# A 17th value in each group of 16 of a channel tile, in a vision kernel on one core

## The diff under test

Each group of 16 values in `act_out`, `act_in` and the scratch gets a 17th that nothing reads, so that neighbouring pixels lie 68 bytes apart. A stored row grows from 512 to 544 values. `act_out` is set to zero once at the start. The last pass still writes and reads `act_out` in packed stretches of 512.

```diff
--- before.py
+++ after.py
@@ -31,6 +31,7 @@
 CH = 512
 MODE = 4 * C
 EPS = 1e-5
+STEP = 17
 
 
 def constants():
@@ -117,7 +118,7 @@
             return table[0:r, a:b]
 
 
-        act_d = nc.dram_tensor("act_scratch", (pairs, 4, C, 4, CH), F32).ap()
+        act_d = nc.dram_tensor("act_scratch", (pairs, 4, C, 4, 32 * STEP), F32).ap()
         x_d = nc.dram_tensor("spectrum_in", (NI, NY, 4 * C * NK), F32).ap()
         y_d = nc.dram_tensor("spectrum_out", (NI, 8 * NY, 8 * T26), F32).ap()
 
@@ -145,7 +146,7 @@
         fc2_bias = sb("fc2_bias", [128, 1])
         fc3_pad = sb("fc3_pad", [128, 32])
         fc3_bias = sb("fc3_bias", [128, 1])
-        act_in = [sb(f"act_in{p}", [128, PX]) for p in range(2)]
+        act_in = [sb(f"act_in{p}", [128, 128 * STEP]) for p in range(2)]
         z_in = [sb(f"z_in{p}", [4 * B24, 2 * 8 * T26]) for p in range(2)]
         v_sb = sb("v_sb", [116, 1024])
         zeros = sb("zeros", [128, CH])
@@ -158,7 +159,7 @@
         act_px = [sb(f"act_px{p}", [128, CH]) for p in range(2)]
         minus_half = sb("minus_half", [128, 16])
         unit = [sb(f"unit{p}", [128, CH]) for p in range(2)]
-        act_out = [sb(f"act_out{p}", [128, PX]) for p in range(2)]
+        act_out = [sb(f"act_out{p}", [128, 128 * STEP]) for p in range(2)]
         spread = sb("spread", [128, 1024])
         f1_sb = sb("f1_sb", [128, 32 * T26])
         f2_sb = [sb(f"f2_sb{p}", [112, 16 * T26]) for p in range(2)]
@@ -394,7 +395,7 @@
                 e.wait_ge(ut_ready, c + 1)
                 if k == 0:
                     at_least(e, st_a[q], 64 * stored)
-                e.activation(act_out[q][:, :].rearrange("p (q x j r) -> p j q r x", q=4, x=32, j=4)[:, k],
+                e.activation(act_out[q][:, :].rearrange("p (q x s) -> p q s x", q=4, x=32)[:, :, 4 * k:4 * k + 4],
                              ut[k % 2][:, :].rearrange("p (q r x) -> p q r x", q=4, r=4), ACT.Identity, bias=shift_col[:, 0:1],
                              scale=gain_col[:, 0:1]).then_inc(act_ready, 1)
 
@@ -467,7 +468,7 @@
                 e.wait_ge(act_ready, c + 1)
                 at_least(e, fx_done, c - 1)
                 e.transpose(act_px[k % 2][:, :].rearrange("p (q r x) -> p q r x", q=4, r=4),
-                            act_out[q][:, :].rearrange("p (q x j r) -> p j q r x", q=4, x=32, j=4)[:, k]).then_inc(px_ready, 1)
+                            act_out[q][:, :].rearrange("p (q x s) -> p q s x", q=4, x=32)[:, :, 4 * k:4 * k + 4]).then_inc(px_ready, 1)
 
             if back2:
                 normal(g0 - 6, 2)
@@ -517,7 +518,7 @@
 
                     e.wait_ge(y_s, 48 * (layer + 1))
                 at_least(e, unit_ready, g0 + j - 3)
-                taps = act_in[p][:, :].rearrange("p (x j r) -> p j r x", j=4, r=4)[:, j]
+                taps = act_in[p][:, :].rearrange("p (x s) -> p s x", s=STEP)[:, 4 * j:4 * j + 4]
                 rows = H[j][:, :].rearrange("p (q r c) -> p r q c", q=4, r=4)
                 for r in range(4):
                     e.matmul(rows[:, r], taps[:, r], conv_block[:, :], start=(r == 0), stop=False, skip_group_check=True)
@@ -1285,6 +1286,8 @@
             e.memset(zeros[:, :], 0.0)
             for p in range(2):
                 e.memset(square[p][:, :].rearrange("p (y c) -> p y c", c=C + 1)[:, :, C:C + 1], EPS)
+            for p in range(2):
+                e.memset(act_out[p][:, :], 0.0)
             e.memset(ones[:, :], 1.0).then_inc(set_up, 1)
             e.memset(minus_half[:, :], -0.5)
             e.wait_ge(param_in, 32)
```

## What the kernel has to compute

```python
h = layer_norm(x @ fc0_w + fc0_b, ln0_g, ln0_b)
h = jnp.transpose(h, (0, 3, 1, 2))
for i in range(LAYERS):
    x1 = spectral_conv(h, w1r[i] + 1j * w1i[i], w2r[i] + 1j * w2i[i])
    x2 = jnp.einsum('bchw,oc->bohw', h, conv_w[i]) + conv_b[i][None, :, None, None]
    h = layer_norm(jnp.transpose(x1 + x2, (0, 2, 3, 1)), ln_g[i], ln_b[i])
    if i < LAYERS - 1:
        h = gelu(h)
    h = jnp.transpose(h, (0, 3, 1, 2))
h = jnp.transpose(h, (0, 2, 3, 1))
h = gelu(h @ fc1_w + fc1_b)
h = gelu(h @ fc2_w + fc2_b)
h = h @ fc3_w + fc3_b
```

## The kernel as it stood

| | us |
|---|---|
| median of three runs | 7876.95 |
| the profiled execution, its time | 7885.14 |
| the profiled execution, its span | 7883.3 |
| PE busy in the span | 6990.0 |
| DVE busy | 4830.9 |
| ACT busy | 4532.2 |
| POOL busy | 3738.0 |

### Its profile

The page is one execution under the profiler, slowest core; times in us unless marked ns, Lnnn a source line. Parts: engine busy times, 40 slices in busy tenths (PEclk is TensorE's granted clock), DMA queues, the critical chain, the costliest instruction groups (busy, mean ns, idle before and its releaser), DMA issues. The chain is left out here.

```text
span 7883.3 us, 128935 instructions
## 1 busy us (share of the span) xinstructions
PE 6990.0 (89%) x38740; PEld 4436.7 (56%) x38740; DVE 4830.9 (61%) x7185; ACT 4532.2 (57%) x7617; POOL 3738.0 (47%) x1364
## 2 busy tenths in 40 slices
PE   7777799999899999899999899999999958888888
PEld 2322466776667767667666644444444435555555
DVE  7888667777567777567777433333333357777775
ACT  6766556666556666456666466666666634444443
POOL 7888457776367767267777144444444300000000
PEclk7888899999999999999999899999999968888888
DMA  3444456666556666556666511111111153222330
GB/s 84 96 95 97 144 149 151 150 152 148 175 140 151 152 149 147 180 141 151 147 148 151 165 44 44 44 44 44 45 50 44 32 130 70 69 69 69 82 84 8
DMA packets 716421, 834.98 MB, mean 106 GB/s; under 512 B 473033, under 2 KB 514121, under 8 KB 683465
## 3 DMA queue, kind: packets, MB, share of 16 engines
q1 hardware_dynamic: 716360, 834.23, 41.7%
HBM read 477.44 MB, written 356.58 MB: 106 GB/s over the span
## 5 line engine op out<-in xcount | busy, mean ns | idle before, releaser
L933 POOL TENSOR_TENSOR sb_rstd<-sb_var,sb_minus_half 128x16 f32<-128x16 f32 x1280 | 3681.0, 2899 | 2609.8 <-DVE sb_var L671 1285.8
L523 PE MATMUL H<-sb_conv_block,sb_act_in 128*128 128x128 f32 x6144 | 1476.9, 389 | 3.6 <-ACT sb_y_sb L1019 2.0
L523 PEld LDWEIGHTS H<-sb_conv_block,sb_act_in 128*128 128x128 f32 x6144 | 1384.6, 310 | 119.5 <-issue 115.4
L689 DVE STREAM_TRANSPOSE sb_act_px<-sb_act_out 128x512 f32<-128x512 f32 x768 | 778.1, 1032 | 331.0 <-ACT sb_act_out L612 331.0
L612 ACT ACTIVATE sb_act_out<-sb_ut,sb_shift_col,sb_gain_col 128x512 f32<-128x512 f32 x768 | 962.3, 1253 | 10.6 <-DVE sb_ut L684 10.6
L604 ACT ACTIVATE sb_square<-H 128x512 f32<-128x512 f32 x768 | 443.3, 603 | 822.9 <-PE H L530 822.9
L671 DVE TENSOR_REDUCE sb_var<-sb_square 128x16 f32<-128x528 f32 x768 | 531.3, 692 | 593.8 <-ACT sb_square L604 593.5
L2325 POOL TENSOR_TENSOR blk_pos<-blk_pos,blk_mag 128x260 f32<-128x260 f32 x32 | 23.4, 750 | 1318.1 <-ACT blk_mag L1983 1318.1
L884 DVE TENSOR_REDUCE sb_var<-sb_square 128x16 f32<-128x528 f32 x256 | 168.0, 698 | 727.3 <-ACT sb_square L835 727.3
L745 PEld LDWEIGHTS H<-sb_conv_block,sb_act_in 128*128 128x128 f32 x2048 | 465.8, 309 | 205.2 <-issue 198.2
L768 PE MATMUL M<-sb_dense,sb_fc_w 128*64 128x512 f32 x2048 | 525.9, 613 | 51.6 <-ACT sb_dense L842 46.5
(11 more groups left out here) (277 smaller groups left out, 11936.7 us busy)
## 6 DMA issues: line engine op xcount, KB each, us to landing
act_scratch<-sb_act_out SPq DMA_DIRECT2D x1024, 256.0 KB, 4.0
sb_act_in<-act_scratch SPq DMA_DIRECT2D x256, 1024.0 KB, 7.8
spectrum_in<-sb_f_sb SPq DMA_DIRECT2D x512, 78.0 KB, 3.5
sb_x_in<-spectrum_in SPq DMA_DIRECT2D x48, 832.0 KB, 4.3
spectrum_out<-sb_y_sb SPq DMA_DIRECT2D x48, 832.0 KB, 4.5
sb_z_in<-spectrum_out SPq DMA_DIRECT2D x512, 78.0 KB, 6.5
blk_rows_b<-scan_rows SPq DMA_DIRECT2D x128, 260.0 KB, 6.7
blk_rows_bb<-scan_rows SPq DMA_DIRECT2D x128, 260.0 KB, 7.7
```

The costliest lines, as they stand in the source:

```text
L523: e.matmul(rows[:, r], taps[:, r], conv_block[:, :], start=(r == 0), stop=False, skip_group_check=True)
L689: e.transpose(act_px[k % 2][:, :].rearrange("p (q r x) -> p q r x", q=4, r=4), act_out[q][:, :].rearrange("p (q x j r) -> p j q r x", q=4, ...
L933: e.tensor_tensor(rstd[j][:, :], var[j][:, :], minus_half[:, :], ALU.pow).then_inc(rstd_ready, 1)
```

## Expected

TensorE was taken to set the pace in middle passes, with POOL's powers as the floor behind it. 7,877 - 500 (middle) - 135 (last) - 40 (first) + 6 (clearing) gave about 7,210 us, range 7,090 to 7,400.

## Timing with the edit

About level: a run takes 0.39% more time than it did.

The kernel after takes 7900.63 us, the median of 11 runs (7889.89 to 7912.83), against 7870.8 us before (11 runs). The ratio is 1.0039, with a 95% interval of 1.003 to 1.0049: slower by 30 us, where 660 us less were forecast.

What follows compares the result with a forecast made beforehand.

Steps and rivals of the forecast that it cites:

- The step that failed: Strided accesses of ScalarE, VectorE, TensorE: a 64-byte step is dear, and 68 was expected to cost what 52 costs.
- The rival named in the prediction: Every element in its own line costs the same at any step; extra bytes and clearing give 7,900 us; slower 0.02.
- the 52-byte row: Mixing stage: eight TensorE transposes with weights stepping 52 bytes take 1.08 us, against 1.91 for eight conv records.
- TensorE's pace in the middle and last passes: TensorE nearly always busy in middle passes, 16.2 us a pair, and busy 880.56 of 950 us in the last.
- The saving put on the convs: TensorE's four convs a pair in a middle pass were to save 4 x 0.83 = 3.3 us.
- VectorE's saving of 0.34 us a transpose: VectorE's strided transpose, 1032 ns against 696 packed: 4 x 0.34 us a pair, shortening hops TensorE and POOL wait for.
- The floor that GpSimd's four powers set to a pair: Middle pass: POOL's 11.49 us stay, plus about 1.5 for normalisation and variance; floor near 13.1 us, 13.6 taken.
- 500 us off the middle passes: Middle passes: 2.6 us off each of 192 pairs, from 16.2 to 13.6 us a pair.
- 135 off the last: Last pass: about 2.1 of 3.3 us a pair arrive, since convs cover ScalarE's latency; 64 x 2.1 = 135 us.
- the 0.57 us put on it: ScalarE's strided Gelu write, 1253 ns against 684 packed: 4 x 0.57 us a pair, shortening hops.
- The clearing was put at 6 us: Before the first pass: clearing the two tiles adds about 6 us.
- The loss of clock that set the upper end: A TensorE that waits more gets a lower clock; called the likelier loss, setting the range's upper end of 7,400 us.

## Looking back

### Why the prediction was wrong

**The main cause: 64 bytes is not a special step, so leaving it gains nothing.** In all three places each value lies apart from the next at 68 bytes as at 64, and that is what is paid for. With the pixels 32, 52, 64 and 68 bytes apart the Gelu into the tile took 1315, 1283, 1253 and 1271 ns. With the values next to each other in all three places it took 811 ns and the kernel 6990.21 us (its convs then read wrong pixels, but it does the same amount of work). The change kept the whole price and added a little to it: 7900.63 us against 7870.8.

**The step that failed** was "the step of 64 bytes is dear, and 68 will cost what 52 costs". For ScalarE and VectorE no row at another scattered step stood behind it, and for TensorE one: eight transposes in the mixing stage, whose weights lie 52 bytes apart, take 1.08 us, eight conv records 1.91. The two are not the same operation. A conv matmul in fp32 is issued as two records; a transpose on TensorE as one. The groups of the mixing stage before show it, since the code has 13 calls of each line for each row of the spectrum (name, shape, count, busy us, mean ns):

```profile
L992 PE MATMUL H<-sb_w_mix,sb_x_t 128*128 128x128 f32 x262 | 37.0, 288 | 11.2 <-DVE sb_w_mix L1043 9.6 <-ACT sb_x_t L1010 1.6
L992 PEld LDWEIGHTS H<-sb_w_mix,sb_x_t 128*128 128x128 f32 x260 | 33.1, 200 | 14.6 <-DVE sb_w_mix L1043 12.3 <-issue 2.3
L977 PE MATMUL H<-sb_table,sb_x_in 128*128 128x128 f32 x136 | 21.3, 284 | 0.0
...
L977 PEld LDWEIGHTS H<-sb_table,sb_x_in 128*128 128x128 f32 x137 | 18.5, 198 | 2.2 <-issue 2.2
```

The matmul has 262 records and the transpose 136; over the whole span it is 1248 and 624. The right neighbour for a conv was the matmul, and it has packed weights: it says what no step costs, not what another step costs. With the convs themselves at 52 bytes, eight records took 2.21 us, more than at 64. The weight loads alone say the same. In the views of one line (ns, min/median/max), the convs of the middle passes at 64 bytes, at 52, and with packed weights:

```profile
L523 PEld LDWEIGHTS H<-sb_conv_block,sb_act_in x6144: 291/311/315, 1021.3 to 4379.2; 128*128 128x128 f32 x199
...
L525 PEld LDWEIGHTS H<-sb_conv_block,sb_act_in x6144: 328/357/358, 1030.3 to 4625.3; 128*128 128x128 f32 x199
...
L523 PEld LDWEIGHTS H<-sb_conv_block,sb_act_in x6144: 186/192/338, 1019.4 to 3940.4; 128*128 128x128 f32 x199
```

At 52 bytes a conv's load takes 357 ns and a transpose's 198. Why a transposing load does not pay for its 52 bytes is not shown by these runs.

**The rival named in the prediction was what happened, and its price of 7,900 us was met by luck.** It said that every value in a place of its own costs the same at any step, and it stood behind a chance of 2% for slower (5% with the 3% for no change) because of the 52-byte row. That nothing is gained came true. That the step makes no difference did not: a conv's weight load takes 334, 357, 311 and 316 ns at 32, 52, 64 and 68 bytes. And its reason for the small loss, more bytes and the clearing, was not the one. With the extra bytes and the clearing but the step at 64, the kernel took 1.0008 times the time before (0.9999 to 1.0017), and its middle passes took 3357 us as before. The loss is nearly all the 68-byte step itself: a pair's 32 conv records grew by about 0.10 us, which over 256 pairs is 26 us of the 30. Why 64 bytes is the cheapest of the four scattered steps is open; the kernels at 32 and 52 bytes also changed the stores.

The Trainium skill has a rule for this, in "Advanced Engine Details and Errata", section "SBUF Cachelines": an engine reads or writes SBUF at full speed only if it hits a 16-byte line at least twice, and pays for each access that goes to a new line. By that rule 68 is no better than 64, and the four steps and the packed run agree with it (1253 to 1315 ns against 811). The transposing load at 52 bytes does not: 198 ns, as for the packed weights' 200. Where between 4 and 32 bytes the price begins was not run.

**What held.** TensorE's pace in the middle and last passes: convs that grew by about 0.10 us a pair made a pair about 0.10 us longer. The saving put on the convs, and that it lies in their weights: with the convs' weights alone taken from neighbouring values eight records fell from 1.91 to 1.07 us and the kernel to 7222.37 us, while with only their output written to neighbouring places they stayed at 1.91. VectorE's saving of 0.34 us a transpose: 1032 to 684 ns. The floor that GpSimd's four powers set to a pair was nearly right: with all three places packed a pair took 12.90 us, 11.49 of it GpSimd, where the forecast had a floor near 13.1.

**What was mis-sized,** had the step's price gone. The forecast took 500 us off the middle passes, 135 off the last and 40 off the first; the kernel with all three places packed puts that to the test. Its middle passes ran from 957.0 to 3704.7 us and gained 3358.1 - 2747.7 = 610 us, its last pass from 3851.0 to 5390.0 us and gained 1755.9 - 1539.0 = 217 us, and its convs began 64 us sooner, at 957.0 and not 1021.3 us. In the last pass the convs' 0.84 us for eight records, 3.4 us a pair, arrived whole, not two thirds of it as forecast. ScalarE's Gelu saved less than the 0.57 us put on it, 0.44 (1253 to 811 ns). The clearing was put at 6 us ahead of the first pass. Two clears take 1.87 us each, part of it under the first load, and TensorE starts at 7.4 instead of 5.2 us. The loss of clock that set the upper end did not come with the change: the granted clock from 1100 to 2050 us is 1.00 before and after. With all packed it is 0.98 there, but that stretch then takes in a mixing stage (1800 to 2050 us: 0.94), and inside the middle pass it is 1.00.

### What to carry to other kernels

A price that goes with a stride is to be compared with no stride before it is put down to one bad number: one odd value of padding helps only if a certain step is bad, and here the scatter itself was. Compare like with like, which means the same kind of instruction with the same number of records for each call; and a rival that fits everything except one row deserves a look at whether that row is about the same thing. What earned here what the padding was meant to earn were values next to each other in each instruction; with all three places packed that was worth 7876 - 6990 = 886 us, in a kernel whose convs read wrong pixels. Whether a layout can have it with the right ones, and without cutting the stores into small pieces, was not tried.

### What the runs showed of the hardware

Values 64 bytes apart instead of next to each other cost three engines half as much again or more: 1253 against 811 ns for 512 fp32 values a partition on ScalarE, 1032 against 684 on VectorE, 1.91 against 1.07 us for eight weight loads with their matmuls on TensorE. The size of the step mattered little beside that: 1315, 1283, 1253 and 1271 ns on ScalarE at 32, 52, 64 and 68 bytes. Two neighbours may be nearly enough on ScalarE. In the mixing stage before, L1019 writes pairs of neighbours 104 bytes apart and L1010 writes packed (name, count, busy us, mean ns):

```profile
L1019 ACT ACTIVATE sb_y_sb<-H 128x512 f32<-128x512 f32 x31 | 20.7, 669 | 24.7 <-PE H L992 24.3
...
L1010 ACT ACTIVATE sb_x_t<-H 128x512 f32<-128x512 f32 x30 | 16.8, 596 | 1.0 <-PE H L977 1.0
```

That is 12% more, not 54%. It is a reading of two rows with different inputs, and no run took it apart.
